# Rounded attention and h rows: transposed by DMA from SyncE instead of by TensorE

### What does this kernel compute?

```python
def _bitlinear(x, w):                       # attention: w_qkv and w_proj
    xq = _act_quant(x)                      # clip(round(x * 127 / max|row|)) / s
    wq = _weight_quant(w)                   # clip(round(w / mean|w|), -1, 1) * mean
    return jnp.einsum('bnc,oc->bno', xq, wq)

def _bitlinear(x, w, b):                    # FFN: w1, b1 and w2, b2
    xq = _activation_quant(_layer_norm(x))
    return jnp.einsum('bsd,fd->bsf', xq, _weight_quant(w)) + b

# x: (4, 2048, 2048), 16 heads of 128, w1: (8192, 2048), w2: (2048, 8192)
xn = _layernorm(x)
attn = _bitlinear(softmax(causal(q @ k.T * SCALE)) @ v, w_proj)   # q, k, v from _bitlinear(xn, w_qkv)
ffn = _bitlinear(gelu(_bitlinear(xn, w1, b1)), w2, b2)
x = x + attn + ffn
```

### What does the change do?

The 40 sets of transposes on TensorE and the 80 copies on ScalarE are gone, and with them the four bf16 PSUM tiles. SyncE issues a transposing DMA per row tile or chunk from `qq` straight to `xp` or `hqT`, in order between its loads of weight pieces. VectorE waits for the landing of that DMA before it writes the `qq` tile again. The second FFN product works on all eight banks from its start, and waits for the chunks of h as it comes to them.

```diff
+    tr_x = ring("tr_x", 2)
+    tr_h = ring("tr_h", 4)
@@ SyncE
-            for n in range(NA + 7, NA + 88):
+            def turn_rows(q):
+                s.wait_ge(v_qp.sem, v_qp.at(q))
+                s.dma_start_transpose(out=bass.AP(xp[q], 0, [[2048, P], [P, CC], [1, P]]),
+                                      in_=qq[0][:, :]).then_inc(tr_x.sem(q), 16)
+
+            def turn_h(c):
+                q, t = divmod(c, NT)
+                s.wait_ge(v_hq.sem, v_hq.at(c))
+                s.dma_start_transpose(out=bass.AP(hqT[q][t], 0, [[2048, P], [P, CC], [1, P]]),
+                                      in_=qq[c % 2][:, :]).then_inc(tr_h.sem(c), 16)
+
+            for n in range(NA + 7, NA + 18):
                 load_piece(n)
-            for n in range(NA + 88, NA + N1 + NPJ + N2):
+            for f in range(3, 16):
+                for k in range(4):
+                    load_piece(NA + 4 * f + 6 + k)
+                if f <= 10:
+                    turn_rows(f - 3)
+            for n in range(NA + 70, NA + 71):
                 load_piece(n)
+            for u in range(32):
+                for c in chunks(u):
+                    turn_h(c)
+                if u % 2 == 1:
+                    load_piece(NA + 71 + u // 2)
+            for m in range(7, N2):
+                load_piece(NA + N1 + NPJ + m)
+                if m < 11:
+                    turn_h(2 * m + 10)
+                    turn_h(2 * m + 11)
@@ VectorE
             def qp_quant(q):
                 v.wait_ge(a_qy.sem, a_qy.at(q))
                 if q >= 1:
-                    v.wait_ge(p_xp.sem, p_xp.at((q - 1, 1)))
+                    v.wait_ge(tr_x.sem(q - 1), tr_x.full(q - 1))
@@
             def hq_quant(c):
                 v.wait_ge(a_hy.sem, a_hy.at(c))
                 if c >= 2:
-                    v.wait_ge(p_hT.sem, p_hT.at((c - 2, 1)))
+                    v.wait_ge(tr_h.sem(c - 2), tr_h.full(c - 2))
+                elif c == 0:
+                    v.wait_ge(tr_x.sem(7), tr_x.full(7))
@@ ScalarE
-                if 4 <= f <= 11 and t == 5:
-                    for hh in range(2):
-                        q = f - 4
-                        a.wait_ge(p_xp.sem, p_xp.at((q, hh)))
-                        a.activation(xp[q][:, hh * 1024:(hh + 1) * 1024], bt[2 + hh][:, :], AF.Copy,
-                                     scale=1.0).then_inc(a_xp.sem, a_xp.up((q, hh)))
@@
-                for hh in range(2):
-                    a.wait_ge(p_hT.sem, p_hT.at((c, hh)))
-                    a.activation(hqT[q][t][:, hh * 1024:(hh + 1) * 1024], bt[bank_of(c, hh)][:, :], AF.Copy,
-                                 scale=1.0).then_inc(a_hT.sem, a_hT.up((c, hh)))
@@ TensorE
-            def xp_t(q):      # 16 transposes of qq[0] into bt[2], bt[3]
-            def hq_t(c):      # 16 transposes of qq[c % 2] into two of bt
...
-                if 4 <= f <= 11 and t == 3:
-                    xp_t(f - 4)
@@ projection
                 if o == 0:
-                    te.wait_ge(a_xp.sem, a_xp.at((t, 1)))
+                    te.wait_ge(tr_x.sem(t), tr_x.full(t))
...
-                for c in chunks(u):
-                    hq_t(c)
@@ second FFN product
-                if o == 0 and fc == 48:
-                    te.wait_ge(a_hT.sem, a_hT.at((24 + t, 1)))
+                if o == 0 and fc % 16 == 0:
+                    te.wait_ge(tr_h.sem(8 * q + t), tr_h.full(8 * q + t))
...
-            for fc in range(24):
-                if fc % 3 == 0:
-                    hq_t(24 + fc // 3)
-                for t in range(6):
-                    ffn2(0, fc, t)
-            for fc in range(24):
-                for t in range(6, NT):
-                    ffn2(0, fc, t)
-            for fc in range(24, FC):
+            for fc in range(FC):
                 for t in range(NT):
                     ffn2(0, fc, t)
```

More of the change, by code:

```diff
@@ L96, in chunks @@
     return range(24 * (u - 6) // 26, 24 * (u - 5) // 26) if u >= 6 else range(0)
-def bank_of(c, hh):
-    return 2 * (c % 2) + hh if c < 24 else 2 + hh
 def early(s):
@@ L306, in build_once @@
         bk = [st.enter_context(nc.psum_tensor(f"bk{i}", [P, 512], F32)) for i in range(8)]
-    with contextlib.ExitStack() as st:
-        st.enter_context(nc.psum_tensor("bk_again", [P, 2048], F32))
-        bt = [st.enter_context(nc.psum_tensor(f"bt{i}", [P, 1024], BF16)) for i in range(4)]
     ld_const = sig("ld_const")
@@ L353, in build_once @@
     a_hy = sig("a_hy")
-    a_xp = sig("a_xp")
-    a_hT = sig("a_hT")
     p_xT = sig("p_xT")
@@ L363, in build_once @@
     p_f = sig("p_f")
-    p_xp = sig("p_xp")
-    p_hT = sig("p_hT")
     p_w2 = sig("p_w2")
@@ L537, in _ @@
                 g.wait_ge(st_acc.sem(k), st_acc.full(k))
-            g.wait_ge(p_hT.sem, p_hT.at((31, 1)))
+            g.wait_ge(tr_h.sem(30), tr_h.full(30))
+            g.wait_ge(tr_h.sem(31), tr_h.full(31))
             load_b2(0)
@@ L1223, in _ @@
             for c in range(32):
-                q, t = divmod(c, NT)
                 if c + 4 < 32:
                     load_h(c + 4)
-                for hh in range(2):
-                    a.wait_ge(p_hT.sem, p_hT.at((c, hh)))
-                    a.activation(hqT[q][t][:, hh * 1024:(hh + 1) * 1024], bt[bank_of(c, hh)][:, :], AF.Copy,
-                                 scale=1.0).then_inc(a_hT.sem, a_hT.up((c, hh)))
                 if c + 2 < 32:
@@ L1411, in _ @@
                     probs_t(sg - 1, 1)
-            def xp_t(q):
[L1414 to L1421, removed]
-            def hq_t(c):
[L1424 to L1438, removed]
             for u in range(16, 16 * NT):
@@ L1442, in _ @@
                 if u == 119:
-                    te.wait_ge(a_xp.sem, a_xp.at((7, 1)))
                     te.wait_ge(v_small.sem, v_small.at(("wsum", 3)))
@@ L1477, in ffn2 @@
                         te.wait_ge(v_acc.sem, v_acc.at(28 + t))
[L1478 to L1481, removed]
+                    elif t == 4:
+                        te.wait_ge(v_z.sem, v_z.at((15, 7)))
+                    elif t == 6:
+                        te.wait_ge(v_small.sem, v_small.at(("wsc", 3)))
                 elif fc == 0:
                     te.wait_ge(v_out.sem, v_out.at((o - 1) * NT + t))
-                if o == 0 and fc == 48:
-                    te.wait_ge(a_hT.sem, a_hT.at((24 + t, 1)))
+                if o == 0 and fc % 16 == 0:
+                    te.wait_ge(tr_h.sem(8 * q + t), tr_h.full(8 * q + t))
                 m = te.matmul(bk[t][:, :], hqT[q][t][:, (fc % 16) * P:(fc % 16 + 1) * P],
```

### What did one profiled run look like?

The page is one execution under the profiler, slowest core; times in us unless marked ns, Lnnn a source line. Parts: engine busy times, 40 slices in busy tenths (PEclk is TensorE's granted clock), DMA queues, the critical chain, the costliest instruction groups (busy, mean ns, idle before and its releaser), DMA issues.

```text
span 2137.8 us, 36008 instructions; the slowest of 8 cores (2126.3 to 2137.8 us)
## 1 busy us (share of the span) xinstructions
PE 1879.8 (88%) x11992; PEld 1051.2 (49%) x11992; DVE 1368.4 (64%) x2238; ACT 1079.9 (51%) x1629; POOL 371.6 (17%) x528
## 2 busy tenths in 40 slices
PE   0320799999999999999889999999899999999997
PEld 0220365756666665757444444444355444444443
DVE  3881746555555555555768999878877496556551
ACT  4987236767666776766565666654288600000000
POOL 0100001011110101110002222222111155233240
PEclk9665899999999999999999999999999999999999
DMA  9999546776777776776537777775699687566531
GB/s 310 326 324 323 174 150 224 260 272 234 273 258 255 249 268 247 267 263 217 209 103 247 265 273 272 274 261 204 208 303 290 201 269 242 189 221 200 203 134 40
DMA packets 84981, 507.93 MB, mean 238 GB/s; under 512 B 11968, under 2 KB 12224, under 8 KB 33984
## 3 DMA queue, kind: packets, MB, share of 16 engines
q1 hardware_dynamic: 35712, 252.89, 34.8%
q0 software_dynamic: 44480, 235.96, 31.3%
q10 hardware_dynamic: 4608, 16.78, 2.8%
HBM read 463.63 MB, written 41.94 MB: 236 GB/s over the span
## 4 chain that ended last, share of the span: by engine, by line
PE 76%; DMA 9%; DVE 6%; issue 5%; ACT 4%; ACTq 0%; DVEq 0%; SPq 0%; POOL 0%; POOLq 0%
PE bk L1486 21%; PE bk L1379 17%; PE ac L1303 9%; PE ac L1289 8%; DMA ws<-wa 8%; PE bk L1462 5%; PE ac L1296 4%; PE tp L1344 3%; PE op L1357 3%; PE sp L1320 2%; PE ac L1379 2%; PE bt L1436 1%; DVE mx L771 1%; DMA ss<-w 1%; ACT ws L1033 1%
## 5 line engine op out<-in xcount | busy, mean ns | idle before, releaser
L1486 PE MATMUL bk<-w2q,hqT 128*128 128x512 fp8e4 x2048 | 450.4, 381 | 5.1 <-DVE ao L1016 5.1
L1379 PE MATMUL bk<-wr,xf 128*128 128x512 fp8e4 x1792 | 388.5, 379 | 0.0
L1486 PEld LDWEIGHTS bk<-w2q,hqT 128*128 128x128 bf16 x2048 | 200.8, 98 | 251.2 <-issue 16.4
L1033 ACT ACTIVATE ss<-ss 128x2048 f32<-128x2048 f32 x144 | 274.7, 1909 | 24.5 <-DMA ss<-wa 14.5
L1111 ACT ACTIVATE pr<-sp,nb,qs 128x2048 bf16<-128x2048 f32 (+7 forms) x128 | 167.9, 1312 | 224.6 <-DVE nb L774 224.5
L1379 PEld LDWEIGHTS bk<-wr,xf 128*128 128x128 bf16 x1792 | 175.1, 98 | 209.1 <-issue 0.2
L604 DVE TENSOR_SCALAR wi<-ws,wsc 128x1024 int32<-128x1024 f32 x176 | 166.9, 948 | 124.8 <-PE bk L1486 122.6
L1303 PE MATMUL ac<-wq,xqT 128*128 128x256 bf16 x2048 | 233.0, 274 | 4.8 <-ACT qT L1095 3.1
L1289 PE MATMUL ac<-xqT,wq 128*128 128x512 bf16 x1024 | 232.8, 382 | 4.5 <-DVE wq L608 4.4
L771 DVE TENSOR_REDUCE mx<-sp 128x1 f32<-128x2048 f32 (+7 forms) x128 | 173.6, 1356 | 72.2 <-PE sp L1321 71.5
L1303 PEld LDWEIGHTS ac<-wq,xqT 128*128 128x128 bf16 x2048 | 199.1, 98 | 29.0 <-issue 5.6
(11 more groups left out here) (156 smaller groups left out, 2367.8 us busy)
## 6 DMA issues: line engine op xcount, KB each, us to landing
ws<-w SPq DMA_DIRECT2D x128, 1024.0 KB, 6.3
ss<-w POOLq DMA_DIRECT2D x110, 1024.0 KB, 7.4
ws<-wa SPq DMA_DIRECT2D x75, 1024.0 KB, 8.7
ss<-wa SPq DMA_DIRECT2D x18, 1024.0 KB, 14.0
sz<-w POOLq DMA_DIRECT2D x18, 1024.0 KB, 7.7
ss<-wp POOLq DMA_DIRECT2D x16, 1024.0 KB, 7.3
h_d<-hr POOLq DMA_DIRECT2D x128, 128.0 KB, 5.3
ws<-wp SPq DMA_DIRECT2D x16, 1024.0 KB, 7.0
```

The costliest lines, as they stand in the source:

```text
L1033: a.activation(buf[:, :], buf[:, :], AF.Abs, accum_out=cs[:, n:n + 1]).then_inc(a_sum.sem, a_sum.up(n))
L1379: m = te.matmul(acc[:, :], xf[t][:, cc * P:(cc + 1) * P], wr[f % 2][:, cc * 512:(cc + 1) * 512], start=(cc == 0), stop=(cc == CC - 1))
L1486: m = te.matmul(bk[t][:, :], hqT[q][t][:, (fc % 16) * P:(fc % 16 + 1) * P], w2q[n % 8][:, e * 512:(e + 1) * 512], start=(fc == 0), stop=(f ...
```

### How long did it take before?

| | before |
|---|---|
| median of 3 runs | 2142.51 us (2142.01 to 2145.15) |
| span of the profiled execution, slowest core | 2137.8 us |
| PE busy | 1879.8 us (88%) |
| DVE busy | 1368.4 us (64%) |
| ACT busy | 1079.9 us (51%) |
| DMA moved | 507.93 MB, mean 238 GB/s |

### Did it help?

The edit cost 4.1% of the run time.

| | before | after |
|---|---|---|
| median | 2142.26 us (4 runs) | 2231.28 us (4 runs) |
| ratio to before | | 1.0413, 95% interval 1.0389 to 1.0437 |
| span of the profiled execution | 2137.8 us | 2233.0 us |
| PE busy | 1879.8 us (88%) | 1866.4 us (84%) |
| ACT busy | 1079.9 us (51%) | 1007.1 us (45%) |

A forecast was written before the change was run, and what follows sets the result against it. TensorE bound the kernel, with DMA engines nearly full; the projection would turn DMA-bound. Terms summed to +24 us at plain-copy price or +71 us at twice that; 45 us was taken, giving 2188 us, range 2104 to 2330.

The forecast's parts named there:

- What TensorE gives back, 35.6 us for 40 sets of 0.89 us: Transposes leaving TensorE's path: 7 us in first FFN product, 21 us in projection, 7 us at start of second product.
- The DMA engines are 92% busy, so only 9 us are free: Projection stretch: 24 transposing DMAs need 47 us with about 9 us free, so it turns DMA-bound, 38 us longer.
- Once to twice the price of a plain copy: Each 512 KB transposing DMA costs 1.95 us of all engines, like an h load, or twice that: +24 to +71 us.
- The high starting point: Sum at plain-copy price: projection 38 us longer, less 14 us saved in the other two stretches, +24 us.
- Two tiles in flight and SyncE's order point the same way: SyncE's in-order queue: tiles freed only at landing, so a chunk takes some 4.2 us or more against 4.34.
- The rival: Prefetch slides into the half-idle stretch after 1664 us, transposes land like copies, TensorE's whole saving arrives: 2105 us; faster 0.27.
- the estimate made from it, above 2500 us: At the skill's 1309 ns per 128x128 block, a chunk would be 21 us and the kernel above 2500 us.

### Why the prediction held, and which of its terms missed

The change moves 40 transposes of 128 x 2048 bf16 rows, 16 blocks each, from TensorE to DMAs that SyncE issues between the weight loads. The forecast was slower, 2188 us in a range of 2104 to 2330; measured were 2231 us, so side and range held, and the forecast loss of 45 us was half of what came. In part that was luck: two of its terms were wrong in opposite directions, and two were missing.

**Main cause.** A transposing DMA of 512 KB costs far more than a copy of 512 KB once other DMAs are at work. With the transposing DMAs replaced by plain copies of the same bytes at the same place the kernel took 2130 us, against 2231 us: 101 us hang on the kind of DMA alone. Copies cut into 2048 packets of 256 bytes, as the transposing DMA has, took 2155 us, so the packet count makes 25 us and the rest of what a transposing DMA does makes 76 us. It depends on the neighbours: with the loads of h moved from ScalarE's queue to SyncE's, behind the transposing DMAs, bytes and packets unchanged, the kernel took 2200 us, 31 us less, and with those loads cut from 512 KB to 16 KB it took 2137 us, 94 us less, of which their own engine time explains 46 to 60 us by an estimate.

The profile of the changed kernel agrees: the chain of waits in the projection (1538 to 1732 us) is 84.8% DMA `hqT<-qq`, with TensorE nowhere in it, and the following rows are SyncE's transposing DMAs (issue in ns, min/median/max) and their landings:

```profile
L417 SPq DMA_TRANSPOSE hqT<-qq x32: 1837/6636/17675, 1538.6 to 1806.0; - x32
L411 SPq DMA_TRANSPOSE xp<-qq x8: 1324/3594/5825, 1175.8 to 1369.2; - x8
...
DMA to landing us min/median/max: 4.3/11.7/22.8
```

For a chunk of h the same instruction holds SyncE for 1.8 us at best and 17.7 us at worst, and the DMAs land after 4.3 to 22.8 us. A chunk of h came every 8.5 us on average, where the old kernel transposed one every 4.7 us over the same 32 chunks (4.34 us in the projection).

**What TensorE gives back, 35.6 us for 40 sets of 0.89 us: right in size, but only 7 us of it arrived.** In the first FFN product TensorE stayed fully busy and the saving came in full: that product took 387.0 us in place of 394.2 us, 7.2 us less for 8 sets. Before, with the transposes between (64 of the 564 matmuls of the first row), it did 500 product matmuls in 111 us, 4.50 per us; after, 4.65 per us. The first row is of before, the second of after (stretch, length, PE, PEld, DVE, ACT, POOL busy, clock, DMA share, GB/s):

```profile
1191.00:1302.00 111.00, 111.00 (x564) 52.25 (x562) 99.43 (x171) 70.37 (x148) 28.90 (x45) 1.00 0.78 275
```

```profile
1200.00:1300.00 100.00, 100.00 (x465) 45.34 (x464) 92.71 (x161) 56.75 (x131) 27.19 (x42) 1.00 0.92 295
```

There the DMA share rose from 0.78 to 0.92, which that stretch could bear: one transposing DMA every 27.6 us, whose packets add up to 3.4 us of the sixteen engines. In the projection and in the second product TensorE came to wait, and its saving there was lost.

**"The DMA engines are 92% busy, so only 9 us are free": wrong.** On this the forecast built a step by which even DMAs at the price of plain copies would make the kernel 24 us slower. With plain copies it was 11 us faster than the old kernel measured beside it (2141 us). In the projection the engines were as good as always busy in both, but moved 296 GB/s before and 379 GB/s with the plain copies. The busy share counts the time in which a packet is open, and it was near 1 well below the rate that the engines reach.

**"Once to twice the price of a plain copy": the term that was mis-sized.** It stood at 1.95 to 3.9 us of the engines for a chunk. The packets of a chunk of h added up to 4.5 us, against 1.3 us for the plain copy. The other traffic suffered as well: the rate fell to 206 GB/s with a share of 1.13, and a 4 KB packet of the stores on GpSimd's queue took 412 ns on average (1540 to 1640 us) against 160 ns before; the packets of the h loads did not get slower (222 ns against 243 ns). The two errors pulled in opposite directions. The high starting point (+24 us where -11 us is right) made up for part of what the price of the DMA was too low.

**A term that was missing: what the issue costs SyncE.** The forecast priced a DMA by its landing and by the engines' time, and its issue at nothing. Worked out from the issues in the trace, SyncE spent 90% of the time between the first and the last chunk in issuing transposing DMAs, 7.6 us for each; with plain copies it was 10% of the time, 0.5 us for each. With four tiles in flight it was 94%.

**"Two tiles in flight and SyncE's order point the same way": half right.** VectorE was indeed held by the landing (117.6 us of waits in the projection), with the weights' rounding behind it. But more tiles in flight don't help: with four row tiles in place of two the kernel took 2234 us. The throughput of the transposing stream is the limit, not its latency. SyncE's order is where the wait then shows: in that kernel two transposing DMAs in turn held it for 22.5 us.

**The rival: the traffic slides and all of TensorE's saving arrives, 2105 us: did not happen.** Even plain copies gave 2130 us, with the DMA engines at a share of 1.00 and the chain mostly on the landings of the copies; the transposing DMAs made the projection 77.6 us longer, from 148.2 to 225.8 us, and ran on beyond it.

**Another term that was missing: the second product.** The last chunks landed after 1806 us, in the middle of its first column, and GpSimd starts the loads for the output only behind them. Waits in the second product (total us, times, longest; b2s is the first of those loads):

```profile
POOL b2s L535 <- DMA hqT<-qq: 59.3, 1, 59.3
PE bk L1464 <- DVE ar L1020: 17.2, 2, 14.6
PE bk L1464 <- DVE ao L1037: 16.9, 13, 13.6
```

From the first matmul of the second product to the end it took 27.5 us more than before, although 7 us of transposes had left it. TensorE sat idle 34.8 us in it against 5.1 us, for the last banks of the projection (17.2 us) and for the first output tiles (16.9 us).

**The clock.** It fell as well: 0.80 on average in the projection, against 0.97 before, and a projection matmul took 429 ns on average against 384 ns. It fell where TensorE sat idle, 91.6 us in this stretch against 11.9 us; that the idling is the reason is not shown by a run of its own. The chain there runs through the DMAs and not through these matmuls.

**The transposing DMA without company.** In the quickest chunks, with next to no other traffic beside them, 2048 packets were through in 1.8 to 2.0 us, against 1.7 us for the quickest plain copy. With this agrees the Trainium skill, "Advanced Engine Details and Errata" (X-Bar Transpose), which has transposing DMAs on trn2 as fast as plain ones. In this kernel's company it doesn't hold: 7.5 us at the median, against 4.2 us for the plain copies at the same place. The quickest chunk made its 16 blocks in 1.8 us, and even 8.5 us for a chunk is 0.53 us for a block. The Trainium skill, "VectorE: DVE Perf Modes" (The three transpose paths), has 1309 ns for a block of 128 x 128, so the estimate made from it, above 2500 us, is not borne out. Merging two of the queues, the h loads onto SyncE's, gave 31 us. The Trainium skill, "DMA: Bandwidth & Descriptors" (Rules for kernel authors), says that spreading DMAs over SP, ACT and GpSimd doesn't add bandwidth, since they run on the same 16 engines; this run fits that.

**What stays open.** Why a transposing DMA costs more beside other traffic was not found; the runs show that it does. Nor is it settled whether the long issue on SyncE causes the slow stream or only reflects it: with the loads of h cut to 16 KB the median issue fell from 6.6 to 4.2 us, so it is no fixed price. With nearly everything on one queue (the h loads moved and the projection's stores cut to 8 KB) the kernel still took 2170 us, with a median issue of 6.1 us, while 256-byte copies from the same place were issued in 0.6 us at the median. So a part of the 76 us is not explained by the neighbours on other queues.

### What carries over to other kernels?

A transposing DMA is cheap only in a stretch where the DMA engines have room and little else runs beside it; in the first FFN product eight of them cost nothing, and 32 among the loads of h cost more than the TensorE time that they freed. Before moving work to DMA, price it by putting a plain copy of the same bytes at the same place. If that gains little (11 us here, of 36 us freed), a costlier kind of DMA will probably lose. Look also at how long an issue holds the engine that also issues the weight loads. When the stream of transposing DMAs had become the chain, more tiles in flight didn't help; fewer queues at once and less traffic beside it did.

### What was unexpected of the hardware?

- The same traffic can move slower over more queues: in the projection 206 GB/s with the h loads on another queue than the transposing DMAs, 251 GB/s with them on the same, right behind them.
- A busy share of 92% at 296 GB/s was no limit: the same engines reached 379 GB/s, and 1.13 of share went with 206 GB/s.
- The transposing DMA holds its issuing engine for 1.3 to 22.7 us, a plain copy of the same bytes for 0.5 us, one in the same 256-byte packets for 0.6 us at the median.
- Cutting a copy of 512 KB from 4 KB packets to 256-byte packets doubled its engine time, from 1.3 to 2.5 us, and cost the kernel 25 us over 40 of them.
- At best the packets of a transposed chunk cost the engines 2.3 us, no more than those of a plain copy in 256-byte packets; on average it was 4.5 us against 2.5 us.
